# Causal attention of two layers: softmax rows divided on VectorE before they are transposed, and every transposed tile copied by ScalarE

## The edit

In layers 2 and 3 the turned rows are already normalised: VectorE takes the reciprocals of one tile's row sums and multiplies the row of exponentials by them in SBUF, one tile ahead of the turns. The four spreading matmuls, the copy of their result and the multiplication of the output go; the output is copied out instead. All copies of turned blocks are on ScalarE, in layer 0 too (where the output is still scaled as before). Scores run three tiles ahead and exponentials two.

```diff
@@ TensorE, layers 2 and 3 @@
                 def turn(n, c):
                     if c == turns_of[i][0]:
-                        pe.wait_ge(t.exp_done, n * (NT * H) + H * (i + 1))
-                    pe.wait_ge(copied[c % 2], n * (NTC // 2) + (c // 2 + CP0))
+                        pe.wait_ge(t.norm_done, n * (NT * H) + H * (i + 1))
+                    pe.wait_ge(t.copied, n * NTC + (c - 1 + CP0))
...
                     if part == 1:
                         mm.then_inc(t.pv_done, 1)
-                        pe.wait_ge(t.rinv_done, n * PAIRS + (j + 1))
-                        for q in range(2):
-                            for h in range(H):
-                                r = (j % 2) * 2 * H + q * H + h
-                                mm = nc.tensor.matmul(VALUES[half(h), (2 + q) * P:(3 + q) * P],
-                                                      t.rinv[:, r:r + 1].to_broadcast([P, D]), t.ident[:, :],
-                                                      start=True, stop=True)
-                        mm.then_inc(t.spread_done, 1)
...
-                        m, i = at(n, s + 2)
+                        m, i = at(n, s + 3)
@@ VectorE, layers 2 and 3 @@
-                def copy(n, c): ...
-                def row_scale(n, j): ...
-                def spread(n, j): ...
-                def normalise(n, g, j): ...
+                def row_scale(n, i):
+                    dve.wait_ge(t.exp_done, n * (NT * H) + H * (i + 1))
+                    at0 = (i % SLOTS) * H
+                    nc.vector.reciprocal(t.rinv[:, at0:at0 + H], t.rsum[:, at0:at0 + H]).then_inc(t.rinv_done, 1)
+                    dve.wait_ge(t.rinv_done, n * NT + (i + 1))
+                    for h in range(H):
+                        row = t.sc[:, i % SLOTS, h, 0:(i + 1) * P]
+                        nc.vector.tensor_scalar(row, row, t.rinv[:, at0 + h:at0 + h + 1], None, ALU.mult).then_inc(t.norm_done, 1)
+
+                def take_output(n, g, j):
+                    dve.wait_ge(t.pv_done, n * PAIRS + (j + 1 + PV0))
+                    nc.vector.tensor_copy(t.oT[:, ds(g * T + j * 2 * P, 2 * P)], VALUES[:, 0:2 * P]).then_inc(t.o_done, 1)
...
                     for s in range(NT):
+                        if s + 1 < NT or more:
+                            row_scale(*at(n, s + 1))
                         if s % 2 == 0 and (s >= 4 or not first):
+                            take_output(*((n, g, (s - 4) // 2) if s >= 4 else (n - 1, g - 1, (s + 4) // 2)))
@@ ScalarE, layers 2 and 3 @@
-                        tr = turns_of[s][1::2] if turns_of[s][0] % 2 == 0 else turns_of[s][0::2]
-                        m, i = at(n, s + 1)
+                        tr = turns_of[s]
+                        m, i = at(n, s + 2)
...
-                        for c in tr[0:1]:
+                        for c in tr[0:2]:
                             copy(n, c)
                         if exp:
                             exponential(m, i, 0)
-                        for c in tr[1:2]:
+                        for c in tr[2:4]:
                             copy(n, c)
                         if exp:
                             exponential(m, i, 1)
@@ layer 0 @@
-    on = [0 if c % 3 == 0 else 1 for c in range(NTC)]
...
                         for c in tr[:cut]:
-                            if on[c] == 1:
-                                copy(n, c)
+                            copy(n, c)
```

More of the change, by code:

```diff
@@ L271, in paired_attention @@
             "low" + tag: ([P, SLOTS * H], F32), "low0" + tag: ([P, SLOTS * H], F32),
-            "rsum" + tag: ([P, SLOTS * H], F32), "rinv" + tag: ([P, 2 * 2 * H], F32), "rT" + tag: ([P, 2 * P], F32),
+            "rsum" + tag: ([P, SLOTS * H], F32), "rinv" + tag: ([P, SLOTS * H], F32),
             "att_out" + tag: ([P, C], F32), "table_in" + tag: ([P, 1], F32)})
-        for n in "hT wbuf qT kT vv sc pT oT mask low low0 rsum rinv rT att_out table_in".split():
+        for n in "hT wbuf qT kT vv sc pT oT mask low low0 rsum rinv att_out table_in".split():
             t[n] = t[n + tag]
         open_sems(nc, ctx, t, f"att{layer}_", LN_SEMS + " w_here unit_done kq_read v_read table_here mask_zero mask_here "
-                  "qk_done ev_done exp_done tr_done copied0 copied1 pv_done rinv_done spread_done rT_done o_done "
+                  "qk_done ev_done exp_done tr_done copied pv_done rinv_done norm_done o_done "
                   "out_done scaled_done x_done")
-        copied = (t.copied0, t.copied1)
         SCORES = [[t.ps_s[slot][:, h * CHUNK:(h + 1) * CHUNK] for h in range(H)] for slot in range(2)]
         TURNED, VALUES, MISC = t.ps_t, t.ps_o[0], t.ps_o[1]
-        EV0, O0, CP0, PV0, SC0 = 4, 1, 1, 2, 1
+        EV0, O0, CP0, PV0, SC0 = 4, 1, 2, 2, 1
         def await_unit_read(pe, n, u):
@@ L385, in values @@
                     if part == 0:
-                        last = turns_of[2 * j + 1][-1] + 1
-                        for e in (0, 1):
-                            pe.wait_ge(copied[e], n * (NTC // 2) + ((last + 1 - e) // 2 + CP0))
+                        pe.wait_ge(t.copied, n * NTC + (turns_of[2 * j + 1][-1] + 1 + CP0))
                         if j == 0:
@@ L429, in start @@
                         await_unit_read(pe, 0, u)
-                    for i in range(2):
+                    for i in range(3):
                         scores(0, chunks_of[i][0], 0)
@@ L436, in group @@
                         tr = turns_of[s]
-                        m, i = at(n, s + 2)
-                        qk = chunks_of[i] if s + 2 < NT or more else []
-                        qk_side = side if s + 2 < NT else 1 - side
+                        m, i = at(n, s + 3)
+                        qk = chunks_of[i] if s + 3 < NT or more else []
+                        qk_side = side if s + 3 < NT else 1 - side
                         for c in tr[0:2]:
@@ L542, in start @@
                     dve.sem_inc(t.o_done, O0)
-                    dve.sem_inc(t.copied0, CP0)
-                    dve.sem_inc(t.copied1, CP0)
                     dve.sem_inc(t.pv_done, PV0)
@@ L552, in start @@
                     dve.wait_ge(t.mask_here, 1)
-                    for i in range(2):
+                    for i in range(3):
                         evacuate(0, chunks_of[i][0])
+                    row_scale(0, 0)
                 def group(n, g, side, first, last, next_b):
@@ L558, in group @@
                     for s in range(NT):
-                        tr = turns_of[s][0::2] if turns_of[s][0] % 2 == 0 else turns_of[s][1::2]
-                        m, i = at(n, s + 2)
-                        qk = chunks_of[i] if s + 2 < NT or more else []
-                        for c in tr[0:1]:
-                            copy(n, c)
-                        if s % 2 == 0 and (s >= 2 or not first):
-                            row_scale(*((n, (s - 2) // 2) if s >= 2 else (n - 1, PAIRS - 1)))
-                        behind = None
-                        if s % 2 == 0 and (s >= 4 or not first):
-                            behind = (n, g, (s - 4) // 2) if s >= 4 else (n - 1, g - 1, (s + 4) // 2)
-                            spread(behind[0], behind[2])
-                        for c in tr[1:2]:
-                            copy(n, c)
-                        if behind:
-                            normalise(*behind)
+                        m, i = at(n, s + 3)
+                        qk = chunks_of[i] if s + 3 < NT or more else []
+                        if s + 1 < NT or more:
+                            row_scale(*at(n, s + 1))
+                        if s % 2 == 0 and (s >= 4 or not first):
+                            take_output(*((n, g, (s - 4) // 2) if s >= 4 else (n - 1, g - 1, (s + 4) // 2)))
                         if last and next_b is not None and s < 2:
@@ L591, in finish @@
                     n = b * groups + (groups - 1)
[L592 to L596, removed]
+                    take_output(n, groups - 1, PAIRS - 2)
+                    take_output(n, groups - 1, PAIRS - 1)
                     for i in range(NT):
@@ L616, in copy @@
                                    TURNED[c % 2][:, 0:m * H * P].rearrange("p (j c) -> p j c", c=P))\
-                        .then_inc(copied[1], 1)
+                        .then_inc(t.copied, 1)
                 def unit(n, u, side, ps):
@@ L629, in start @@
                 def start():
+                    act.sem_inc(t.copied, CP0)
                     nc.scalar.activation(t.table_in[:, :], t.minus_half[:, 0:1], ACT.Exp).then_inc(t.table_here, 1)
@@ L632, in start @@
                         unit(0, u, 0, unit_bank(u))
-                    for h in range(H):
-                        exponential(0, 0, h)
+                    for i in range(2):
+                        for h in range(H):
+                            exponential(0, i, h)
                 def group(n, g, side, first, last, next_b):
@@ L638, in group @@
                     for s in range(NT):
```

(32 more changed lines are left out.)

## The program it belongs to

```python
# layer 2 (layer 3 is the same but for 4 shared key/value heads and a scale on q)
q, k, v = split(h @ W_qkv)                       # 16 heads of 64
score = einsum('bihd,bjhd->bijh', q, k) / 64 ** 0.5
wmat = softmax(causal(score), axis=2)            # 1024 x 1024 for each batch and head
out = einsum('bijh,bjhd->bihd', wmat, v)
x = x + ga * (out @ W_out)
```

## The kernel as it stood

| what | value |
|---|---|
| median of 3 runs | 4895.76 us (4881.12 to 4896.73) |
| profiled execution, its own time | 4894.92 us |
| its span in the profile | 4893.1 us |
| TensorE matmul (PE) busy | 4294.8 us, 88% |
| TensorE weight load (PEld) busy | 2835.5 us, 58% |
| VectorE (DVE) busy | 2802.9 us, 57% |
| ScalarE (ACT) busy | 2279.6 us, 47% |
| GpSimd (POOL) busy | 282.3 us, 6% |
| mean granted TensorE clock | 0.947 of full speed |

### Its profile

How to read it: one execution, slowest core, us unless ns; L and a number is a source line. 1 busy time by engine, 2 the same in 40 slices (tenths; PEclk the granted TensorE clock), 3 DMA queues, 4 the chain that set the end, 5 groups by cost and what they waited for, 6 DMA issues and landing times. The chain is left out here.

```text
span 4893.1 us, 96476 instructions
## 1 busy us (share of the span) xinstructions
PE 4294.8 (88%) x33178; PEld 2835.5 (58%) x33178; DVE 2802.9 (57%) x8977; ACT 2279.6 (47%) x5067; POOL 282.3 (6%) x328
## 2 busy tenths in 40 slices
PE   6888888887964799989999999999669999999997
PEld 4555555555733566665565665655445655656655
DVE  5766667664445211116666656666676656566656
ACT  2656566562340233335545545455235445455453
POOL 1111111110040000000000000000210000000000
PEclk8999999998986899999999999999789999999998
DMA  2000000001000000000000000000000000000000
GB/s 67 2 2 2 2 2 2 2 2 44 1 0 0 1 0 0 0 16 8 5 7 6 6 7 7 6 6 4 1 6 7 6 7 5 7 6 7 6 6 18
DMA packets 22151, 35.31 MB, mean 7 GB/s; under 512 B 4314, under 2 KB 18531, under 8 KB 21219
## 3 DMA queue, kind: packets, MB, share of 16 engines
q1 hardware_dynamic: 21730, 29.94, 2.0%
HBM read 27.84 MB, written 2.10 MB: 6 GB/s over the span
## 5 line engine op out<-in xcount | busy, mean ns | idle before, releaser
L615 ACT COPY pT_L<-ps_t 128x512 f32<-128x512 f32 (+1 forms) x640 | 347.1, 542 | 1149.8 <-PE ps_t L379 1143.0
L607 ACT ACTIVATE sc_L<-sc_L,low_L 128x128 f32<-128x128 f32 (+7 forms) x1024 | 789.6, 773 | 32.6 <-DVE low_L L492 22.4
L379 PE MATMUL ps_t<-ident,sc_L 128*128 128x128 f32 x4608 | 665.3, 281 | 30.0 <-issue 10.8
L397 PE MATMUL ps_o<-pT_L,vv_L 128*64 128x256 f32 (+1 forms) x5120 | 610.8, 368 | 84.2 <-DVE oT_L L514 84.2
L379 PEld LDWEIGHTS ps_t<-ident,sc_L 128*128 128x128 f32 x4608 | 501.2, 141 | 269.5 <-issue 183.2
L368 PE MATMUL ps_s<-kT_L,qT_L 64*128 64x512 f32 (+3 forms) x3072 | 639.1, 521 | 1.7 <-issue 1.7
L499 DVE COPY pT_L<-ps_t 128x512 f32<-128x512 f32 (+1 forms) x640 | 406.8, 636 | 332.9 <-PE ps_t L379 309.1
L397 PEld LDWEIGHTS ps_o<-pT_L,vv_L 128*64 128x64 f32 x5120 | 334.7, 136 | 410.0 <-issue 191.0
L486 DVE TENSOR_SCALAR_CACHE_REDUCE sc_L<-ps_s 128x512 f32<-128x512 f32 x512 | 333.3, 689 | 215.3 <-PE ps_s L368 215.3
L1231 PEld LDWEIGHTS ps_o<-f_w,hid_F 128*128 128x128 f32 x3328 | 393.3, 192 | 64.8 <-issue 60.0
L368 PEld LDWEIGHTS ps_s<-kT_L,qT_L 64*128 64x128 f32 x3072 | 254.3, 186 | 282.6 <-issue 231.8
(11 more groups left out here) (335 smaller groups left out, 5723.8 us busy)
## 6 DMA issues: line engine op xcount, KB each, us to landing
wbuf_L<-in_wqkv SPq DMA_DIRECT2D x64, 192.0 KB, 2.4
f_w<-in_f_w SPq DMA_DIRECT2D x2, 2304.0 KB, 11.1
f_w<-in_f_w SPq DMA_DIRECT2D x2, 1024.0 KB, 6.9
out_x<-x SPq DMA_DIRECT2D x4, 512.0 KB, 3.2
wmod<-in_wmod SPq DMA_DIRECT2D x1, 1536.0 KB, 7.0
w_out<-in_w_out SPq DMA_DIRECT2D x2, 512.0 KB, 4.3
cos<-in_cos SPq DMA_DIRECT2D x1, 512.0 KB, 5.0
sin<-in_sin SPq DMA_DIRECT2D x1, 512.0 KB, 6.0
```

What stands on the lines that cost most here:

```text
L379: mm = nc.tensor.transpose(TURNED[c % 2][:, (q * H + h) * P:(q * H + h + 1) * P], t.sc[:, i % SLOTS, h, (k + q) * P:(k + q + 1) * P], t.id ...
L397: mm = nc.tensor.matmul(VALUES[half(h), q0:2 * P], t.vv[:, side, k, half(h)], t.pT[:, j % 2, k * H + h, q0:2 * P], start=(k == 0), stop=(k ...
L607: nc.scalar.activation(t.sc[:, i % SLOTS, h, 0:w], t.sc[:, i % SLOTS, h, 0:w], ACT.Exp, bias=t.low[:, r:r + 1], scale=-1.0, accum_out=t.rs ...
L615: nc.scalar.copy(t.pT[:, i // 2 % 2, k * H:(k + m) * H, (i % 2) * P:(i % 2 + 1) * P], TURNED[c % 2][:, 0:m * H * P].rearrange("p (j c) -> ...
```

## Timing with the edit

| | before | after |
|---|---|---|
| median | 4895.27 us (4881.12 to 4896.73, 4 runs) | 4684.41 us (4683.70 to 4688.39, 4 runs) |
| profiled execution, its own time | 4894.92 us | 4683.7 us |
| its span | 4893.1 us | 4681.9 us |
| PE busy | 4294.8 us | 4154.4 us |
| DVE busy | 2802.9 us | 2718.5 us |

A forecast was written before the change was run, and what follows sets the result against it. The prediction took TensorE to bound layers 2 and 3, busy 96.2 of 100 us. From 4896 us it took 156 for spreading matmuls and 25 for waits, and added 35 for new waits: 4750 us, range 4690 to 4850.

The forecast's parts named there:

- within the waits, +10 net for all of them: Layers 2 and 3: no separate term for copies or look-ahead; only 25 us back from waits and 35 us of new waits.
- TensorE is busy 96.2 of 100 us, so what leaves its queue comes off the time.: Layers 2 and 3: TensorE bounds the kernel, so removed work shortens the time unless another engine fills up.
- The spreading matmuls cost 156 us.: Layers 2 and 3: 2,048 spreading matmuls at 76 ns each leave TensorE, taking 156 us off the time.
- 25 us back for the shorter chain to the output: Before the value matmuls: TensorE's 76.9 us wait for VectorE's scaled output shrinks, with one copy as chain; 25 us back.
- 35 us for new waits: Allowance of 35 us added for new waits: widest rows, and two banks with a single copier.
- Running one more tile ahead should cover the uneven tiles.: Layers 2 and 3: one more tile of look-ahead should cover uneven tiles, with VectorE and ScalarE below TensorE; no separate size.
- The feared slow side of the prediction, late rows: VectorE delivers normalised rows late; 512 tiles lose 0.4 us each, 205 us, about 4920 us; slower by over 0.3%: chance 0.07.
- The loads.: Layers 2 and 3: VectorE rises to about 83% and ScalarE to about 72%, both staying below TensorE.
- the bound of 750: VectorE's 918 row multiplications, 576 elements on average, take at most about 750 ns each, 690 us in all.
- Layer 0: even.: Layer 0: no matmul goes; TensorE's 47.7 us wait for VectorE's copies shrinks, but copies queue behind long exponentials; taken as even.

## Looking back

### Why the prediction was on the right side and still missed

The prediction said 4750 us, range 4690 to 4850; measured were 4684.41 us, 211 us below before (4895.27 us). The direction was right, and the range missed by 5.6 us. That it missed by so little is luck: two large errors of opposite sign stood in the sum. The matmuls were to bring 156 us and their removal brought 42; the copies and the look-ahead were put at nothing or less and brought about 165. By stages, from one trace of each kernel (the rows of layers 2 and 3 are cumulative; same code differed by up to 22 us between traces, so the 31 us of the look-ahead is of the size of that scatter; the medians, added up, give 32 for it):

| part | predicted | measured |
|---|---|---|
| layer 0: all copies on ScalarE | 0 | -57 to -60 us |
| layers 2 and 3: all copies on ScalarE | within the waits, +10 net for all of them | -76 us |
| layers 2 and 3: look-ahead 3 and 2 | as above | -31 us |
| layers 2 and 3: early division, no spreading matmuls | -156 us | -42 us |

**The main cause** of the 211 us is the one copier. With all copies of turned blocks on ScalarE, layer 0 alone gained 56.5 us, layers 2 and 3 alone 76.4 us: 133 us of 211. The medians, each against runs of the kernel before in the same comparison, give 49 and 71 us: 121 of 197, the same share. VectorE executes in order, and each copy had to wait there for a turn of TensorE, while what TensorE needed next stood behind it: the scaled output (84.2 us of waits of TensorE, 8.6 with the copies gone and nothing else changed, while the wait for exponentials rose from 6.5 to 46.1), and in layer 0 the bank of the next projection (51.0 us, 15.2 after). That it was the waiting, not the load, is shown for layer 0: 192 idle multiplications put in the copies' places brought VectorE back to 709 us of work (712 before) and cost 3.9 us of the 56.5 in that stage. (The whole kernel lost 22.6 us by it; the rest arose in layer 2, whose code was the same, and its cause stays open.) The same test was not made in layers 2 and 3: there, that it was the waiting is argued from the waits. A copy is also shorter on ScalarE, 601 instead of 686 to 689 ns in layer 0 and 548 instead of 636 ns in layers 2 and 3. That explains little of it: in layer 0 TensorE stood 30 times for a copy of VectorE's before the projections, so 0.09 us each would be 3 of the 51.0 us, and in layers 2 and 3 it stood only 7.7 us for the copies themselves.

**"TensorE is busy 96.2 of 100 us, so what leaves its queue comes off the time."** This premise left out too much. With copies on ScalarE and the longer look-ahead, but the same matmuls, two windows of 100 us showed TensorE busy throughout, with 750 and 741 matmul records instead of 714, and layers 2 and 3 took 107 us less (2530.3 against 2637.3 us). In their two attentions TensorE had stood 125.2 of 2482.1 us, of which the prediction gave back 25 and charged 35; 32.8 us were left of it here. The busy time of the same 17,450 matmul records fell as well, from 2356.9 to 2342.0 us, so the idle time of before did not hold all that there was to win. Records overlap, so part of a late start can hide in busy time, and the granted clock of these stretches differed by up to 0.01; the two aren't separated. The Trainium skill, "Perfetto Trace Analysis", Identifying the Most-Contended Engine, has it that matmul busy time isn't a good measure of how near TensorE is to its limit, and that the busy share of weight loads (beside the share of peak arithmetic) is to be used instead. The traces agree in so far as that share could still rise, from 59.69 of 100 us before to 62.5 in the two windows without idle time.

**"The spreading matmuls cost 156 us."** This is the term that was mis-sized. Busy time of a group isn't what its absence saves: four of them were busy 0.61 us, but moved the next turn by 0.43 to 0.44 us, 113 us for 256 pairs (TensorE's busy time in the traces changed by 100 us when they left with the early division and by 105 us when they were put back). And then the kernel had to be able to use it. Put back into the changed kernel, they cost 58 us; the whole early division, taken out with the rest left in, cost 44 us by the medians and 42 by the stages. The difference is waits: TensorE's idle time rose by 60 us with the early division. In the changed kernel it stands for the `kT` copy, which shares ScalarE's queue with all the other copies (22.9 us), for the output (25.8 us, 8.8 without the early division) and for divided rows (22.1 us).

**"25 us back for the shorter chain to the output, 35 us for new waits."** The wait for the output did fall, by 58 us (84.2 to 25.8), but not because its chain is shorter: with the old chain and only the copies moved it fell by 76 (84.2 to 8.6). New waits were foreseen at 35 us and are 45 us (`kT` and rows) on the record. The net in the stage, copies and look-ahead together, was 107 us of gain where 10 us of loss had been put down.

**"Running one more tile ahead should cover the uneven tiles."** Right in that late rows stayed small (22.1 us), and far more needed than I thought: with the old look-ahead (and the division behind the evacuations) the kernel took 5896.63 us, since exponential, division, turn and copy of a tile ran one behind the other and TensorE waited 717.7 us for divided rows. Some 288 us of the loss are TensorE's matmuls at a lower granted clock, 0.90 to 0.91 instead of 0.99 of full speed. The feared slow side of the prediction, late rows, is thus real, only its trigger isn't VectorE's load but its place in the order.

**The loads.** VectorE was put at 83% and is at 70 to 73; the row multiplication took 517 ns on average against the bound of 750. It ran 751 ns for 1024 elements and 284 for 128, or 0.52 ns for each further element; the two-tensor multiplication that served as bound had taken 688 ns for 512, and a two-tensor addition in SBUF 292 ns for 128, or 1.03 ns for each further element. The Trainium skill, "VectorE: DVE Perf Modes", the perf-mode tier table, has float32 `tensor_scalar` in SBUF at twice the rate and `tensor_tensor` at the single rate; the traces agree. ScalarE was put at 72% and is at 70.

**"Layer 0: even."** The wait that would shrink was named (47.7 us in the stretch read) and then set against copies queuing behind exponentials. That cost was guessed at; the trace of after has 15.2 us of waits for ScalarE's copies at the projections and 8.1 at the values. TensorE stood 107.9 us instead of 146.0 in this stage. The granted clock there also rose, from 0.96 to 0.98 of full speed (both are mixes of its 1.2 and 2.4 GHz levels), and the same 10,328 matmul records were busy 871.66 us instead of 892.59: 21 of the 60 us came with the clock, for which the prediction had no term.

### What to carry to other kernels

Before you price a change by what it takes off the busiest engine, look for operations in another engine's in-order queue that wait for that engine: what stands behind them is late however lightly that engine is loaded, and moving them off may be worth more than the work removed (133 us against 42 here). Price removed matmuls by the distance between the starts of their neighbours, not by their busy time, and then ask which wait comes up next. When a step is added to a chain that crosses engines, count the tiles of look-ahead that it needs: one tile less, with the division at the end of VectorE's step, cost 1212 us here, against 42 us that the step had brought.

### What the runs showed that I had not expected

- A matmul share of 96.2 in 100 us at full clock left 4% of the stage to be had: the same matmuls ran in 107 us less of 2637 with other engines' work reordered.
- The idle multiplications of 128x512 that were put on VectorE in layer 0 slowed a neighbour: GpSimd's 128x128 multiplication there took 777 ns on average with them and 456 ns without, and layer 0 ended 3.9 us later. Whether these 3.9 us come from it wasn't tried.
- Identical code of layers 2 and 3 took 2631.6 us in one kernel (4784.8 - 2153.2) and 2653.3 us (4807.2 - 2153.9) in another that differed in layer 0 only. TensorE's wait for the scaled output was 80.6 us in the one and 93.9 us in the other. What sets it wasn't tried.
